# First loads on two queues ahead of the constants, expert weights and tables prepared inside the last batch, two adding transfers of one expert in flight

### What is the reference?

```python
x = x + attention(layernorm(x))            # 512x512 scores, softmax, values
x = x + fp8_linear(layernorm(x))           # quantized 256x256
x = x + selective_scan_block(layernorm(x)) # conv, 16 states per channel, 512 channels, gate
# mixture of experts, 8 experts, 2 for each token, 352 wide, and a shared expert 704 wide
h = layernorm(x)                           # what the last part sees
scores = softmax(h @ gate_w.T)
w = scores * in_top2(scores)
g, u = split(h @ experts_gate_up[e].T)     # for each expert e
out = sum_e w[:, e] * ((silu(g) * u) @ experts_down[e].T)
x = x + out + sigmoid(h @ shared_gate.T) * shared_expert(h)
```

### What does the change do?

The first `x` and the two score weights are now the first transfers of the SyncE queue, ahead of the initial semaphore increments; the other constants are split over the SyncE and the ScalarE queue, and VectorE prepares the constants behind the first statistics. Tiles of the stage `layers` lie in one region whose parts come free in the last batch, in which the expert weights are loaded there, one expert behind each row broadcast of the scans. The tail and pad rows are written and the tables computed within the late part of the last batch. In the tile loop of `experts`, TensorE, ScalarE and VectorE keep their work for a tile; the loops of TensorE and ScalarE hold three pairs of tiles in a body. GpSimd may issue an adding transfer while the one before is in flight if both tiles belong to one expert, by a table `fencei` of semaphore values. The diff, cut to its core:

```diff
+        region = psb("region", [P, 2 * MC * T + E * WE])
+        eidi, rowi, runi = psb("eidi", [1, SLOTS_T], i32), psb("rowi", [1, SLOTS_T], i32), psb("runi", [1, E], i32)
+        fencei = psb("fencei", [1, SLOTS_T], i32)
         banks = [top.enter_context(nc.psum_tensor(f"bank{k}", [P, 512], fp32)) for k in range(8)]
-        layers(nc, sem, a, out, ident, identb, cum, banks, bd, xs_d)
+        layers(nc, sem, a, out, ident, identb, cum, banks, bd, xs_d, region, eidi, rowi, runi, fencei)
 
         nc.clear_and_free_semaphores(taken)
         nc.all_engine_barrier()
-        experts(nc, sem, a, out, ident, run, banks, xs_d)
...
+        first = [(wl, a["w_lhs"]), (wr, a["w_rhs"])]
...
         @block.sync
         def _(sp_):
+            x_v = a["x"].rearrange("b (j p) d -> p (b j) d", p=P)
+
+            def load(b):
+                if b > 0:
+                    before(sp_, "x2_ready", b)
+                sp_.dma_start(x[:, :, :], x_v[:, bass.ds(b * TT, TT), :]).then_inc(S("x_loaded"), 16)
+
+            load(0)
+            for t, src in first:
+                sp_.dma_start(ap(t), src).then_inc(wlr_loaded, 16)
+            for t, src in small[:len(small) // 2]:
+                sp_.dma_start(ap(t), src).then_inc(a_loaded, 16)
             start_at_one(sp_, list(PER), scan.full)
-            x_v = a["x"].rearrange("b (j p) d -> p (b j) d", p=P)
-
-            def load(b):
-                before(sp_, "x2_ready", b)
-                sp_.dma_start(x[:, :, :], x_v[:, bass.ds(b * TT, TT), :]).then_inc(S("x_loaded"), 16)
-
-            load(0)
-            for t, src in small:
-                sp_.dma_start(ap(t), src).then_inc(a_loaded, 16)
             for t, src in large:
...
+                turn(b, b % 2, loads_after=NROW)
+            turn(NB - 2, 0, loads_after=None)
+            done(sp_, "b_stored", NB - 1)
+            rows(NB - 1, range(NS - E - NROW))
+            for name, b in (("x2_ready", NB - 1), ("r4T_ready", NB - 1), ("zs_ready", NB - 1), ("cT_ready", NB - 1), ("delta_ready", NB - 1),
+                            ("du_ready", NB - 2), ("da_ready", NB - 2), ("x3_ready", NB - 2)):
+                done(sp_, name, b)
+            for e in range(E):
+                rows(NB - 1, [NS - E - NROW + e])
+                sp_.dma_start(w_gu[:, e, :, :], a["e_gu"][e].rearrange("(c p) n -> p c n", p=P)).then_inc(ew_loaded, 16)
+                sp_.dma_start(w_dn[:, e, 0:2, :], a["e_dn"][e, 0:2 * P, :].rearrange("(k p) n -> p k n", p=P)).then_inc(ew_loaded, 16)
+                sp_.dma_start(w_dn[0:IC[2][1], e, 2, :], a["e_dn"][e, 2 * P:I, :]).then_inc(ew_loaded, 16)
+            rows(NB - 1, range(NS - NROW, NS))
+            sp_.wait_ge(blank_ready, 1)
+            for k in range(E):
+                sp_.dma_start(xs_d[E * ROOM + k * P:E * ROOM + (k + 1) * P, :], blank).then_inc(tails_in, 16)
+            sp_.wait_ge(run_known, 1)
+            for e in range(E):
+                used = sp_.value_load(runi[0:1, e:e + 1], min_val=0, max_val=E * ROOM)
+                sp_.dma_start(xs_d[bass.ds(used, P), :], blank).then_inc(pads_in, 16)
+            sp_.wait_ge(ew_loaded, 16 * 3 * E)
+            sp_.wait_ge(tails_in, 16 * E)
+            sp_.wait_ge(pads_in, 16 * E)
             sp_.wait_ge(S("out_stored"), 16 * (NB + 1))
 
...
+                if b == NB - 1:
+                    done(pool, "scan_done", b)
+                    g.memset(blank, 0.0).then_inc(blank_made, 1)
...
+                    pool.wait_ge(blank_made, 1)
+                    g.iota(blank[:, D + 1:DX].bitcast(i32), pattern=[[0, 1]], base=NB * T, channel_multiplier=1).then_inc(blank_ready, 1)
                 rstd_of(b, 5, 3)
                 yield AT["tags"][0]
                 done(pool, "x4_ready", b)
...
-            act.wait_ge(a_loaded, 16 * len(small))
             out_v = out[0:NB * T, :].rearrange("(g p) d -> p g d", p=P)
-            f(amat[:, :, :], alog[:, :, :], ACT.Exp).then_inc(consts, 1)
+            for t, src in small[len(small) // 2:]:
+                act.dma_start(ap(t), src).then_inc(a_loaded, 16)
             def normed(b, n, mvn, src, dst, name):
                 done(act, f"shift{n}", b)
...
+                    if b == 0 and c == 0:
+                        act.wait_ge(wlr_loaded, 16 * len(first))
                     attn.filled(act, f"xT{c}", b)
                     f(xl[:, c, :], attn[f"xT{c}", b][:, :], ACT.Copy, scale=wl[:, c:c + 1]).then_inc(S("xl_ready"), 1)
                     f(xr[:, c, :], attn[f"xT{c}", b][:, :], ACT.Copy, scale=wr[:, c:c + 1]).then_inc(S("xr_ready"), 1)
+                if b == 0:
+                    act.wait_ge(a_loaded, 16 * len(small))
+                    f(amat[:, :, :], alog[:, :, :], ACT.Exp).then_inc(consts, 1)
                 for i in range(TT):
                     yield AT["probs"][i]
...
+            def constants():
+                dve.wait_ge(a_loaded, 16 * len(small))
...
                 stats(b, 1, 0, x)
+                if b == 0:
+                    constants()
 
...
+                        v.tensor_copy(runi[:, :], run[0:1, :]).then_inc(run_known, 1)
 
                 def gate_of(n):
...
+                def tables():
...
+
+                    dve.wait_ge(places_made, 4)
+                    link(v.tensor_tensor(padf, run[:, :], first_row, ALU.subtract))
+                    link(v.tensor_scalar(padf, padf, float(P - 1), None, ALU.add))
...
+                    link(v.tensor_tensor(eid, past[:, 0, :], past[:, 1, :], ALU.add))
+                    for e in range(2, E - 1):
+                        link(v.tensor_tensor(eid, eid, past[:, e, :], ALU.add))
+                    v.tensor_copy(eidi[:, :], eid).then_inc(table_ready, 1)
+                    link(v.tensor_tensor(group, eid, past[:, E - 1, :], ALU.add))
+                    link(v.tensor_tensor(fence[:, 1:], group[:, 1:], group[:, 0:SLOTS_T - 1], ALU.is_equal))
+                    link(v.scalar_tensor_tensor(fence[:, 1:], group[:, 1:], float(E), fence[:, 1:], ALU.is_lt, ALU.mult))
+                    link(v.scalar_tensor_tensor(fence[:, 1:], fence[:, 1:], -16.0, turns_before[:, 2:SLOTS_T + 1], ALU.mult, ALU.add))
+                    v.tensor_scalar(fencei[:, 1:], fence[:, 1:], 16.0, None, ALU.max).then_inc(table_ready, 1)
+                    link(v.scalar_tensor_tensor(row, past[:, 0, :], gap[0:1, 0:1], tstart, ALU.mult, ALU.add))
+                    for e in range(1, E):
+                        link(v.scalar_tensor_tensor(row, past[:, e, :], gap[0:1, e:e + 1], row, ALU.mult, ALU.add))
+                    v.tensor_copy(rowi[:, :], row).then_inc(table_ready, 1)
+
                 def base_of(k):
+                    if k == 0 and b == NB - 1:
+                        tables()
                     late.filled(dve, f"d{k}", b)
                     if k == 0:
                         done(dve, "sg2_ready", b)
...
+def expert_weights(region):
+
+    each = region[:, MC * T:MC * T + E * WE].rearrange("p (e f) -> p e f", e=E)
+    return (each[:, :, 0:DC * 2 * I].rearrange("p e (c n) -> p e c n", c=DC),
+            each[:, :, DC * 2 * I:WE].rearrange("p e (k d) -> p e k d", k=len(IC)))
+
...
-                sp_.wait_ge(blank_ready, 1)
-                for k in range(E):
-                    sp_.dma_start(xs_d[E * ROOM + k * P:E * ROOM + (k + 1) * P, :], blank[:, :]).then_inc(tails_in, 16)
-                sp_.wait_ge(tails_in, 16 * E)
-                sp_.wait_ge(pads_in, 16 * E)
-                sp_.wait_ge(table_ready, 2)
                 with sp_.Fori(0, SLOTS_T // 2) as t:
                     for k in range(2):
                         at = sp_.value_load(rowi[0:1, bass.ds(t * 2 + k, 1)], min_val=0, max_val=E * ROOM + E * P - P)
@@ -1413,15 +1506,18 @@
                 rows_in(0, 0)
                 turn((0, 0), (1, 0))
                 turn((1, 0), (0, 1), None, (0, 0))
-                with eng.Fori(0, SLOTS_T // 2 - 2) as t:
-                    turn((0, t + 1), (1, t + 1), (0, t), (1, t))
-                    turn((1, t + 1), (0, t + 2), (1, t), (0, t + 1))
+                with eng.Fori(0, (SLOTS_T // 2 - 2) // PAIRS) as n:
+                    for k in range(PAIRS):
+                        t = n * PAIRS + k
+                        turn((0, t + 1), (1, t + 1), (0, t), (1, t))
+                        turn((1, t + 1), (0, t + 2), (1, t), (0, t + 1))
                 turn((0, LAST), (1, LAST), (0, LAST - 1), (1, LAST - 1))
                 turn((1, LAST), None, (1, LAST - 1), (0, LAST))
...
+            PAIRS = 3
...
-                pe.wait_ge(w_loaded, 16 * E * (1 + len(IC)))
-                pe.wait_ge(table_ready, 2)
                 expert_turns(pe, gate_up, rows_in, down, hidden)
 
...
+                def add(k, i, fence=None):
+                    pool.wait_ge(ids_ready[k], i + 1)
+                    pool.wait_ge(ye_ready[k], i + 3)
+                    if fence:
+                        pool.wait_ge(ye_out[1 - k], fence(k, i))
+                    pool.sem_inc(waited, 1)
```

(161 more changed lines are left out.)

71 lines of the change are left out of this document (22 added, 49 removed).

### Where does the old version spend its time?

How to read it: one execution, slowest core, us unless ns; L and a number is a source line. 1 busy time by engine, 2 the same in 40 slices (tenths; PEclk the granted TensorE clock), 3 DMA queues, 4 the chain that set the end, 5 groups by cost and what they waited for, 6 DMA issues and landing times. The chain is left out here.

```text
span 3542.6 us, 46535 instructions
## 1 busy us (share of the span) xinstructions
PE 2906.6 (82%) x12696; PEld 1877.5 (53%) x12697; DVE 2575.6 (73%) x4149; ACT 2043.0 (58%) x3770; POOL 2601.8 (73%) x2481
## 2 busy tenths in 40 slices
PE   2776979797988888797979788888877679999997
PEld 1444555555555564555555555555454356666664
DVE  2498989899898989898999989898978312222221
ACT  2577667676766767767767667676654123333332
POOL 1389898888989898989899898989898223333333
PEclk8887989899999999898989999999887789999998
DMA  2001111111111011111111110101111243333332
GB/s 71 19 31 33 34 42 38 38 40 37 45 34 48 28 50 32 45 34 42 40 38 38 40 48 28 51 29 41 34 42 39 73 110 54 54 53 54 53 51 43
DMA packets 113256, 155.35 MB, mean 44 GB/s; under 512 B 15600, under 2 KB 72368, under 8 KB 113072
## 3 DMA queue, kind: packets, MB, share of 16 engines
q1 hardware_dynamic: 72624, 99.79, 9.6%
q0 software_dynamic: 26112, 35.81, 5.9%
q10 hardware_dynamic: 14336, 17.57, 1.5%
HBM read 107.36 MB, written 45.76 MB: 43 GB/s over the span
## 5 line engine op out<-in xcount | busy, mean ns | idle before, releaser
L810 POOL TENSOR_TENSOR dbu<-du,bbc 128x512 f32<-128x512 f32 x1024 | 1296.2, 1282 | 112.6 <-DVE h L1328 106.2
L1328 DVE TENSOR_TENSOR_SCAN h<-bank,dbu 128x512 f32<-128x512 f32 x1024 | 1225.4, 1210 | 153.7 <-ACT bank L1012 94.2
L1012 ACT ACTIVATE bank<-delta,amat 128x512 f32<-128x512 f32 x1024 | 703.3, 691 | 319.3 <-DVE h L1328 306.6
L638 PE MATMUL bank<-ident,h 128*128 128x128 f32 x4096 | 629.4, 290 | 266.0 <-DVE acc L1318 236.2
L638 PEld LDWEIGHTS bank<-ident,h 128*128 128x128 f32 x4096 | 500.5, 149 | 554.1 <-DVE acc L1318 219.7
L796 POOL TENSOR_TENSOR acc<-acc,hTc 128x512 f32<-128x512 f32 x480 | 610.1, 1271 | 97.8 <-ACT hTc L996 95.4
L1531 POOL DMA_INDIRECT out<-ye,ids x136 | 213.7, 1571 | 450.2 <-issue 236.9
L996 ACT ACTIVATE hTc<-bank,cT 128x512 f32<-128x512 f32 x480 | 327.1, 682 | 252.5 <-PE bank L638 252.2
L1578 DVE SCALAR_TENSOR_TENSOR gg<-gt,bank 128x352 f32<-128x352 f32 x136 | 70.9, 522 | 499.9 <-ACT gt L1481 499.9
L1318 DVE SCALAR_TENSOR_TENSOR acc<-bank,cT,acc 128x512 f32<-128x512 f32 x544 | 394.1, 729 | 40.5 <-PE bank L638 38.7
L592 PE MATMUL bank<-x4T,w_su 128*128 128x512 f32 (+1 forms) x768 | 395.5, 619 | 10.7 <-DVE score L1227 10.7
(11 more groups left out here) (200 smaller groups left out, 4382.3 us busy)
## 6 DMA issues: line engine op xcount, KB each, us to landing
bbc<-b_scratch SPq DMA_DIRECT2D x256, 256.0 KB, 3.1
xe<-slots_in SPq DMA_DIRECT2D x136, 129.0 KB
x<-in_x SPq DMA_DIRECT2D x16, 512.0 KB, 3.9
out<-x ACTq DMA_DIRECT2D x16, 512.0 KB, 2.9
w_gu<-in_e_gu ACTq DMA_DIRECT2D x8, 704.0 KB
out<-ye,ids POOLq DMA_INDIRECT x136, 3.8
slots_in<-x,pos POOLq DMA_INDIRECT x128
w_dn<-in_e_dn ACTq DMA_DIRECT2D x16, 128.0 KB
```

The lines of the kernel that those rows point to most:

```text
L638: last = tr(scan[f"hT{s}.{t}"][:, m * P:(m + 1) * P], h[:, s % 2, m, t * P:(t + 1) * P], ident[:, :])
L810: g.tensor_tensor(dbu[:, n % 4, :], du[:, m, :], bbc[:, (b * NS + s) % NROW, :], ALU.mult).then_inc(S("dbu_ready"), 1)
L1012: f(db(n)[:, :], delta[:, par, m, :], ACT.Exp, scale=amat[:, m, s:s + 1]).then_inc(S("da_ready"), 1)
L1328: v.tensor_tensor_scan(h[:, s % 2, m, :], db(n)[:, :], dbu[:, n % 4, :], 0.0, ALU.mult, ALU.add)\
```

### How fast was the old version?

| what | value |
|---|---|
| median of three runs | 3536.71 us (3534.97 to 3543.54) |
| profiled execution | 3544.69 us, its span 3542.6 us |
| TensorE busy | 2906.6 us (82%) |
| VectorE busy | 2575.6 us (73%) |
| ScalarE busy | 2043.0 us (58%) |
| GpSimd busy | 2601.8 us (73%) |
| window 2900 to 2940 us: TensorE busy, granted clock, share of the DMA engines | 38.02 of 40 us, 1.00, 0.33 |
| window 3500 to 3542 us: the same | 24.08 of 42 us, 0.75, 0.25 |

### What did the forecast say?

The prediction took adding transfers, one after the other, to bound the tile loop at 4.94 us a tile, with TensorE next; 3536.7 - 53 - 32 - 16 = 3436 us. It predicted 3437 us, between 3418 and 3466.

### What happened to the run time?

Run time went down by 3.8%.

The changed kernel takes 3398.98 us (median of 4 runs, 3393.82 to 3405.98), beside 3535.84 us for the kernel before (4 runs, 3529.2 to 3543.54). The ratio is 0.9615 with a 95% interval of 0.9593 to 0.9638, so the kernel is 3.85% faster.

The account below looks back on a forecast made before the run.

Parts of the forecast that it names:

- The mis-sized term: Tile loop: TensorE's own work of 4.50 us a tile sets a pace of 4.55 instead of 4.94: 53 us less.
- Start of the loop: Ahead of the tile loop: with weights, pads and tables ready, it starts near 2821 us, 32 us less.
- The 2 or 3 us: Ahead of the loop: tables take VectorE about 8 us, partly in 6.3 us of idle time; at most this returns.
- Start of the kernel: Before the first statistics at 25.90 us: semaphores and x ready by about 9 us, constants hidden, 16 us less.
- The way to slower that was named: Last scans and tile loop: 36 us of loading returns, overlapping adds make a tile 5.3 us; about 3569 us, chance 0.01.

### Why was the prediction too cautious?

**Main cause of the outcome.** The kernel got 3.85% faster mostly because the adding transfers of the expert stage no longer set the pace of its tile loop: GpSimd no longer waits for one to land before it prepares the next, and TensorE sets the pace instead. With its loop put back to one add after the other, and all else as changed, the kernel took 3498.86 us, a ratio of 0.9871 instead of 0.9615: 91 of the 137 us. In the traces a tile went from 4.94 to 4.23 us, and the 135 tiles from 667.3 to 571.1 us. The two parts of that edit are separable. With the new loop order and every add still held back until the one before had landed, a tile took 4.62 us and the kernel had a ratio of 0.975; lifting the hold inside an expert brought 4.23.

**The mis-sized term.** The step that failed is the size of TensorE's own work. The prediction said that the adds bound the loop and that TensorE would bind it next, and so it came. But it took 4.50 us as TensorE's own work for a tile and 4.55 as the new pace, so 53 us less; the trace has 4.23 us and 96 us less, and the run with the old GpSimd loop says 91. With 91 in place of 53 the same sum gives 3536.7 - 91 - 32 - 16 = 3398 us, beside 3399 measured, so by that sum this term accounts for the miss. The prediction also gave the gain to two transfers in flight, and put no price on the new order of GpSimd's loop, which brought 0.32 of the 0.71 us with never two in flight. How fast GpSimd would go without TensorE behind it is not shown.

The 4.50 were read between two transposes of the kernel before, in a stretch with no idle time between matmul records. It was not free of waits. There the down product (L1462) began 0.40 us after the start of the transpose group (2938.37 to 2938.77), and in the kernel after 0.22 us; the other 0.10 us lie in the down product itself, 1.40 us against 1.30 up to the next group.

```profile
2937.26 0.47 ACT L1492 ACTIVATE ye<-bank,slot_tag 128x256 f32<-128x256 f32 x1 [3.19 <-issue]
...
2937.90 0.27 ACT L1486 ACTIVATE hT<-bank 96x128 f32<-96x128 f32 x1
...
2938.77 1.56 PE L1462 MATMUL bank<-w_dn,hT 128*128 x6
```

In the kernel's code the down product waits for ScalarE's copy of the hidden values (L1486); ScalarE makes that copy behind the result (L1492), and the result waits for a landed add, here the one that landed at 2937.04 us. The copy ended at 2938.17 us, 0.60 us ahead of the down product; in the tiles on either side, where TensorE shows idle time, the same distance is 0.59 and 0.61 us.

The kernel before shows TensorE's own pace too, at the start of its loop, before the wait for landed adds reaches it. Over seven tiles its transposes are 4.22 us apart there:

```profile
2870.29 0.38 PE L1437 MATMUL bank<-ident,xe 128*128 128x128 f32 x2
...
2874.51 0.38 PE L1437 MATMUL bank<-ident,xe 128*128 128x128 f32 x2
...
2899.81 0.38 PE L1437 MATMUL bank<-ident,xe 128*128 128x128 f32 x2
```

That is (2899.81 - 2870.29)/7 = 4.22 us, with the same work and the same loop, so the number could have been read before the change.

In the kernel after, the four groups follow one another at 0.22, 1.30, 0.33 and 2.37 us, 4.22 in all. That it was the waits and not the turns of TensorE's and ScalarE's loops is shown by the run with one pair of tiles in a body instead of three: its tile took 4.23 us and the kernel 3405.29 us, the same ratio within the interval. With serial adds, one pair and three pairs gave 3499.57 and 3498.86 us.

How little "busy" says of TensorE is seen in one stretch of the loop of three kernels, 2870 to 3340 us: TensorE's busy time, its weight loads, VectorE, ScalarE, GpSimd, then the granted clock and the share of the DMA engines. First the kernel before (4.94 us for a tile), then the new order with every add held until the one before had landed (4.62), then the kernel after (4.23).

```profile
2870.00:3340.00 470.00, 444.44 (x1839) 300.75 (x1838) 114.14 (x291) 153.53 (x481) 170.72 (x192) 1.00 0.34 54
```

```profile
2870.00:3340.00 470.00, 463.61 (x1938) 321.03 (x1937) 117.97 (x306) 166.69 (x510) 180.53 (x204) 1.00 0.36 57
```

```profile
2870.00:3340.00 470.00, 470.00 (x2119) 347.08 (x2118) 134.84 (x336) 195.59 (x557) 198.00 (x224) 1.00 0.39 62
```

Matmul records fill 95% of the stretch in the first, which would leave 5% to gain; yet 15% more of them fit in it after (2119 against 1839). The weight loads went from 64% to 74%, a factor of 1.154, the same as the matmuls' count (1.152). In the first 30 us of the loop of the kernel before (2870 to 2900 us) they are at 74% too, 22.13 us. The granted clock is 1.00, the 2.4 GHz level, in all three, so it had no part in this. The Trainium skill, "Perfetto Trace Analysis", section "Identifying the Most-Contended Engine", says that matmul busy time is no good measure of how near TensorE is to its limit, because matmuls are pipelined, and that the arithmetic rate and the weight loads' busy share are to be used. These traces agree for the weight loads: their share rose with the work done while the matmul share could hardly rise. With TensorE setting the pace it was 74% and not 100%, so it has to be compared with that of a stretch in which TensorE is fed early.

**Start of the loop.** The prediction took 32 us for weights, pads and tables made ready early; from the last scan to TensorE's first tile the traces have 111.5 and 80.4 us, so 31.1. It put the whole on the weight loading. With only the weights loaded behind the barrier, that stretch was 103.9 us, and the kernel took 3431.93 and 3432.39 us in two of its four executions, a ratio of 0.968: the weights are 23.5 us of it, and the other 7.6 us go with the pads and tables, whose transfers had been issued while the weights loaded (36.0 us of loading with them, 27.6 without). That it is their traffic that slowed the loading was not tried by itself. The 2 or 3 us that the tables were expected to return did not come: from the start of the shared expert's last product to the last store it is 12.95 us before (2800.04 to 2812.99) and 12.94 after (2777.16 to 2790.10), as TensorE and not VectorE ends that stretch.

**Start of the kernel.** Predicted 16 us; the first statistics moved from 25.90 to 9.41 us and the first scan from 165.3 to 149.1, so 16.2 us up to there. With the old start put back the first scan came at 166.1 us and the median was 3410.69 us, but the ratio (0.9632, 0.9608 to 0.9657, beside 0.9615) is not fine enough to say how much of the 16 us reaches the end.

**The scans.** The traces have 6.9 us less between the first and the last scan. Seven profiled executions of kernels with the new code and either start have 2565.9 to 2583.5 us there, before has 2576.5, so this is scatter between executions, and no gain of the change is claimed for it.

**The way to slower that was named.** It asked for late row broadcasts under the last scans and for adds that slow each other. Neither came. In the last 115 us up to the last scan, GpSimd was busy 108.44 us with the weights loading beside it (35% of the DMA engines) and 108.45 us without (10%). And the adds hardly meet: in the kernel after they are issued 4.23 us apart, and where every add was held until the one before had landed, one took 3.8 us to land.

### What carries over to other kernels?

When a chain of transfers that must land sets the pace, count what the issuing engine does between a landing and the next issue: here 1.09 us of 4.94, of which re-ordering the loop removed 0.3, and letting the next issue begin before the landing hid another 0.39, until TensorE set the pace, though two transfers hardly ever overlap. Before taking an engine's own time for the next bound from a trace in which it is fed late, look for a stretch in which it is fed early, in the same trace, as in the first 30 us of this loop, or compare the weight loads' share: matmul records stretched over waits made TensorE look 95% full when 15% more fitted in. A large load that has no consumer for 100 us can go under a stage that leaves the transfer engines mostly free, as 8 MB did here at no cost that the scans show.

### What had not been expected

- The new order of GpSimd's loop, with no transfer overlapping another, took a tile from 4.94 to 4.62 us. Adds of different experts must be kept apart, since both experts of a token add to its row of `out`. The price of keeping all adds apart is 0.975 against 0.9615, or 48 us. The Trainium skill, "DMA: Bandwidth & Descriptors", section "Rules for kernel authors", says that an accumulating transfer to bytes that another one still works on can lose a write, and that the earlier one's semaphore has to be waited for; no run here shows such a loss.
- Two of four executions of the kernel with the weights behind the barrier took 3930 and 5855 us, with mean granted clocks of 0.724 and 1.0; the other two had 0.917 and 0.919 and took 3432 us. No other kernel here did this, and what caused it stays open.
- The tail of the kernel after has five adds that were held until the one before had landed, 4.27 to 4.62 us apart, since by the kernel's code the tiles that belong to no expert are kept apart too; they cost 1.3 us in all over the 4.23 of the others.
